# Splitting the attention weights token-major and turning them by DMA, in a fused attention and mixture-of-experts kernel

## What was changed

P stays token-major while it is split: GpSimd normalises it (cross first), ScalarE writes the upper fp16 half of P from SBUF into a new buffer psrc, and VectorE the lower half; then one DMA per step, issued by SyncE, transposes all 20 blocks of 128x128 (both halves of self, and the cross blocks with the upper and lower half side by side) into pT. TensorE's ten transposes of P per step are gone. The cross product goes to bank T1 instead of VB, with two matmuls of 512 columns instead of six of 256. The projection of the context moves from bank A1 to T0. The readers on ScalarE are split into smaller pieces, and the order of work on TensorE, ScalarE, VectorE and GpSimd is new, as are many of the waits. The last ticks, in which the attention drains, follow the same pattern.

```diff
+PJ = HPG * ST
+PSELF = ST * PJ * P
+PCOLS = 2 * PSELF + 2 * PJ * SC
+PX0 = 2 * PSELF // P
...
-        prob = sb("prob", [P, 2, HPG * ST, S], F32)
-        probx = sb("probx", [P, 2, HPG * ST, SC], F32)
+        prob = sb("prob", [P, 2, ST, PJ, P], F32)
+        probx = sb("probx", [P, 2, PJ, SC], F32)
         nmx = sb("nmx", [P, 2, 8], F32)
         lsum = sb("lsum", [P, 2, 8], F32)
         rl = sb("rl", [P, 2, 8], F32)
-        pT = sb("pT", [P, 2, 5, HPG * S], F16)
+        psrc = sb("psrc", [P, 2, PCOLS], F16)
+        pT = sb("pT", [P, 2, PCOLS // P, P], F16)
...
+            def flip(n):
+
+                p = n % 2
+                done(sp, d_pl, n); done(sp, d_plx, n)
+                done(sp, mm_xo, n - 2)
+                sp.dma_start_transpose(pT[:, p, :, :], psrc[:, p, :]).then_inc(ld_pT[p], 16)
...
+            for n in range(1, STEPS - 4):
+                flip(n)
...
-                def transpose_p(n, p, k):
-                    o, s = (T0, mm_p0) if k == 0 else (T1, mm_p1)
-                    if k == 0:
-                        done(pe, g_norm, n)
-                        if live(n + 2):
-                            done(pe, d_qxT, n + 2)
-                        else:
-                            done(pe, d_px, n - 1)
-                    elif live(n + 2):
-                        done(pe, a_kT, n + 2)
-                    else:
-                        done(pe, d_p1, n - 1)
-                    for j in range(HPG * ST):
-                        last = nc.tensor.transpose(o[:, j * P:(j + 1) * P], prob[:, p, j, k * P:(k + 1) * P], idt[:, :])
-                    last.then_inc(s, 1)
...
-                def transpose_px(n, p):
-                    done(pe, d_p0, n)
-                    for h in range(HPG):
-                        both = probx[:, p, h * ST:(h + 1) * ST, :].rearrange("p t c -> p (t c)")
-                        last = nc.tensor.transpose(T0[:, h * P:(h + 1) * P], both, idt[:, :])
-                    last.then_inc(mm_px, 1)
...
+                def pv_core(n, p, vg):
+                    pe.wait_ge(ld_pT[p], (b * (G // 2) + (g - 4) // 2 + 1) * 16)
+                    done(pe, a_core, n - 1)
...
+                        hi, lo = (pT[:, p, k * 2 * PJ + t * PJ:k * 2 * PJ + (t + 1) * PJ, :].rearrange("p j s -> p (j s)")
+                                  for k in range(2))
+                        last = split3(VB[:, :], v_hi[:, vg, t, :], v_lo[:, vg, t, :], hi, lo,
                                       start=(t == 0), stop=(t == ST - 1))
                     last.then_inc(mm_core, 1)
 
-                def pv_cross(n, p, vg, t):
-
-                    if t == 0:
-                        done(pe, d_px, n)
-                        done(pe, a_core, n)
+                def pv_cross(n, p, vg):
+                    if live(n + 3):
+                        done(pe, a_kT, n + 3)
                     else:
-                        done(pe, mm_xo_half, n)
-                    r = slice(t * SC, (t + 1) * SC)
-                    o = VB[:, :].rearrange("p (h t s) -> p h t s", h=HPG, t=ST)[:, :, t, :]
-                    hi, lo = (pT[r, p, 4, i * HPG * P:(i + 1) * HPG * P] for i in range(2))
-                    split3(o, vx_hi[r, vg, :], vx_lo[r, vg, :], hi, lo).then_inc((mm_xo_half, mm_xo)[t], 1)
+                        done(pe, a_xo, n - 1)
+                    both = pT[:, p, PX0:PX0 + PJ, :].rearrange("p j s -> p (j s)")
+                    nc.tensor.matmul(T1[:, :], vx_hi[:, vg, :], both, start=True, stop=False)
+                    nc.tensor.matmul(T1[:, :], vx_lo[0:SC, vg, :], both[0:SC], start=False, stop=True).then_inc(mm_xo, 1)
...
                 if live(n0): project_q(n0, 0)
-                if live(n0 - 5): pv_cross(n0 - 5, par(5), (g - 5) % G, 1)
-                if live(n0 - 1): transpose_q(n0 - 1, par(1), 0)
                 if live(n0 - 1): transpose_q(n0 - 1, par(1), 1)
                 if live(n0): project_q(n0, 1)
+                if live(n0 - 1): transpose_q(n0 - 1, par(1), 0)
+                if live(n0): project_x(n0)
                 if live(n0): project_kv(n0)
-                if live(n0 - 3): transpose_p(n0 - 3, par(3), 0)
-                if live(n0): project_x(n0)
+                if live(n0 - 2): scores_cross(n0 - 2, par(2))
                 if live(n0 - 1): transpose_k(n0 - 1, par(1))
-                if live(n0 - 2): scores_cross(n0 - 2, par(2))
-                if live(n0 - 4): pv_core(n0 - 4, par(4), (g - 4) % G)
-                if live(n0 - 3): transpose_p(n0 - 3, par(3), 1)
-                if live(n0 - 3): transpose_px(n0 - 3, par(3))
-                if g == FRONT_G and live(n0):
-                    done(pe, d_vx, n0)
+                if live(n0 - 4): pv_core(n0 - 4, par(4), group(4))
+                if g == FRONT_G:
+                    done(pe, a_q1, n0)
                     done(pe, fr_z2, b + 1)
                     transpose_tokens(z, fr_T)
-                if g == TAIL_G and live(n0) and live(b - 1, B):
-                    done(pe, d_vx, n0)
+                if g == TAIL_G and live(b - 1, B):
+                    done(pe, a_q1, n0)
                     done(pe, ta_z, b - 1)
                     transpose_tokens(zf, ta_T)
-                for h in range(HPG):
-                    if live(n0 - 1): scores_self(n0 - 1, par(1), h)
+                if live(n0 - 1): scores_self(n0 - 1, par(1), 0)
+                if live(n0 - 4): pv_cross(n0 - 4, par(4), group(4))
+                if live(n0 - 1): scores_self(n0 - 1, par(1), 1)
                 if isinstance(n0, int) and n0 == LAGS:
                     pe.wait_ge(ld_wp, 16)
-                if live(n0 - LAGS): project_out(n0 - LAGS, par(LAGS), (g - LAGS) % G)
-                if live(n0 - 4): pv_cross(n0 - 4, par(4), (g - 4) % G, 0)
+                if live(n0 - 5): project_out(n0 - 5, par(5), group(5))
...
-                def high_p(n, p, k):
-
-                    o, s, r = ((T0, mm_p0, a_p0), (T1, mm_p1, a_p1), (T0, mm_px, a_px))[k]
-                    done(act, s, n)
-                    done(act, mm_xo if k == 2 else mm_core, n - 2)
-                    n_ = HPG * P if k == 2 else HPG * S
-                    nc.scalar.activation(pT[:, p, 4 if k == 2 else k, 0:n_], o[:, 0:n_], ACT.Copy, scale=PSCALE).then_inc(r, 1)
...
+                def turned(n, p, lag):
+                    if live(n - 2):
+                        act.wait_ge(ld_pT[p], half(lag) * 16)
+
+                def high_px(n, p, lag):
+                    done(act, g_normx, n)
+                    turned(n, p, lag)
+                    nc.scalar.activation(pair(p)[:, :, 0, :], probx[:, p, :, :], ACT.Copy, scale=PSCALE).then_inc(a_phx, 1)
+
+                def high_p(n, p, lag):
+                    done(act, g_norm, n)
+                    turned(n, p, lag)
+                    nc.scalar.activation(psrc[:, p, 0:PSELF], prob[:, p, :, :, :].rearrange("p k j s -> p (k j s)"), ACT.Copy,
+                                         scale=PSCALE).then_inc(a_ph, 1)
+
...
-                if live(n0): read_q(n0, par(0), 0)
-                if live(n0 - 5): scale_out(n0 - 5, par(5), 1, (g - 5) % G)
-                if live(n0): read_q(n0, par(0), 1)
+                if live(n0 - 5): scale_out(n0 - 5, par(5), 1, group(5))
+                if live(n0): copy_q(n0, par(0), 0)
+                if live(n0): square_q(n0, par(0), 0)
+                if live(n0): square_q(n0, par(0), 1)
+                if live(n0 - 3): high_px(n0 - 3, par(3), 3)
+                if live(n0): copy_q(n0, par(0), 1)
                 for k in preps[:-1]:
                     high(k)
                 for k in preps[-1:]:
                     scale(k)
-                if live(n0): read_kv(n0, par(0))
-                if live(n0 - 3): high_p(n0 - 3, par(3), 0)
-                if live(n0): read_x(n0, par(0))
+                if live(n0): square_x(n0, par(0))
+                if live(n0): high_vx(n0)
+                if live(n0): square_k(n0, par(0))
+                if live(n0): copy_k(n0, par(0))
+                if live(n0 - 3): high_p(n0 - 3, par(3), 3)
                 if live(n0 - 1): key_maps(n0 - 1, par(1))
                 if live(n0 - 2): exp_cross(n0 - 2, par(2))
-                if live(n0 - 4): scale_out(n0 - 4, par(4), 0, (g - 4) % G)
-                if live(n0 - 3): high_p(n0 - 3, par(3), 2)
-                if live(n0 - 3): high_p(n0 - 3, par(3), 1)
-                if g == FRONT_G and live(n0):
+                if live(n0): high_v(n0)
+                if live(n0 - 4): scale_out(n0 - 4, par(4), 0, group(4))
+                if live(n0): copy_x(n0, par(0))
...
-                def low_p(n, p, k):
-
-                    o, s, r = ((T0, a_p0, d_p0), (T1, a_p1, d_p1), (T0, a_px, d_px))[k]
-                    n_ = HPG * P if k == 2 else HPG * S
-                    hi, lo = (pT[:, p, 4, 0:n_], pT[:, p, 4, n_:2 * n_]) if k == 2 else (pT[:, p, k, :], pT[:, p, ST + k, :])
-                    done(dve, s, n)
```

(107 more changed lines are left out.)

274 lines of the change are left out of this document (145 added, 129 removed).

## What the kernel has to compute

```python
def _gqa(q, k, v):
    scale = 1.0 / np.sqrt(q.shape[-1])
    scores = jnp.einsum('bsghd,btgd->bghst', q, k) * scale
    p = jax.nn.softmax(scores, axis=-1)
    return jnp.einsum('bghst,btgd->bsghd', p, v)
...
core = _gqa(q, k, v).reshape(b, s, nh * d)        # 256 tokens x 256 keys
xout = _gqa(qx, kx, vx).reshape(b, s, nh * d)     # 256 tokens x 64 keys
cat = jnp.concatenate([core, xout], axis=-1)
catq = _div_clamp_fp8(cat, proj_smooth)
return jnp.einsum('bsi,oi->bso', catq, wproj) * (proj_in_scale * proj_w_scale)
...
x = x + jnp.tanh(g_xattn[0]) * _L0_xattn_ref(...)
x = x + jnp.tanh(g_ffn[0]) * _L0_ffn_ref(...)
```

## Baseline

| | before |
|---|---|
| measured, median of 3 | 1148.11 us |
| the profiled execution: its own time, span | 1149.74 us, 1147.9 us |
| busy, share of the span: PE, DVE, ACT, POOL | 91%, 79%, 67%, 61% |
| busy in 400 to 500 us: PE, PEld, DVE, ACT, POOL | 95.05, 73.56, 90.55, 81.37, 71.52 us |
| granted TensorE clock in 400 to 500 us | 1.00 |
| busy in 1000 to 1148 us (feed-forward): PE, DVE, ACT, POOL | 142.55, 46.09, 37.44, 39.38 us |
| moved by DMA in 300 to 800 us | 1 GB/s and less |

### Its profile

One profiled execution on the slowest core, in us unless ns is written; L12 is line 12 of the kernel. 1 busy time (PEld: TensorE's weight loads), 2 busy tenths in 40 slices (PEclk: granted clock), 3 DMA queues, 4 the chain that ended last, 5 costly groups with the idle time before them and its releaser, 6 DMA issues.

```text
span 1147.9 us, 22622 instructions
## 1 busy us (share of the span) xinstructions
PE 1046.3 (91%) x7648; PEld 752.4 (66%) x7648; DVE 908.3 (79%) x1779; ACT 766.8 (67%) x2442; POOL 697.4 (61%) x533
## 2 busy tenths in 40 slices
PE   1557999999999999999999999999999999999998
PEld 1345677776776777677677767777776555555554
DVE  8898899998998999899899989989998683332332
ACT  3365878877887888788788878878887543222222
POOL 4676778677676857776686677768674242222222
PEclk9777899999999999999999999999999999999999
DMA  9321000000000000000000000000002110000000
GB/s 257 95 73 38 1 2 1 1 1 1 0 0 1 0 0 0 1 0 0 1 0 0 0 1 0 0 1 0 0 19 67 55 52 20 1 19 0 1 17 19
DMA packets 17409, 21.45 MB, mean 19 GB/s; under 512 B 1360, under 2 KB 15024, under 8 KB 17344
## 3 DMA queue, kind: packets, MB, share of 16 engines
q1 hardware_dynamic: 13232, 18.67, 5.1%
q0 software_dynamic: 4112, 2.10, 1.3%
HBM read 20.76 MB, written 2.10 MB: 20 GB/s over the span
## 4 chain that ended last, share of the span: by engine, by line
DVE 51%; issue 19%; PE 12%; ACT 12%; POOL 4%; DVEq 0%; DMA 0%; ACTq 0%; POOLq 0%
DVE yb L1044 8%; DVE nmx L987 8%; DVE pT L996 6%; DVE ss L1019 5%; POOL pT L1396 4%; ACT raw L689 4%; DVE var L1030 3%; DVE ss L1028 3%; ACT prob L730 3%; ACT yb L748 2%; DVE qT L1013 2%; DVE zq L904 2%; ACT sq L688 2%; PE S L338 2%; DVE yb L1041 2%
## 5 line engine op out<-in xcount | busy, mean ns | idle before, releaser
L1306 POOL TENSOR_TENSOR rstd<-var,mhalf 128x8 f32<-128x8 f32 (+1 forms) x128 | 174.4, 1362 | 204.9 <-DVE var L1023 200.8
L301 PE MATMUL A<-w_hi,xq 128*128 128x256 f16 (+1 forms) x1024 | 185.4, 250 | 41.3 <-ACT raw L689 22.2
L1358 POOL TENSOR_TENSOR raw<-raw,rstd 128x1024 f32<-128x1024 f32 (+1 forms) x128 | 185.0, 1445 | 10.0
L730 ACT ACTIVATE prob<-S,nmx 128x256 f32<-128x256 f32 x256 | 119.0, 470 | 105.6 <-DVE nmx L987 105.5
L302 PE MATMUL A<-w_lo,xq 128*128 128x256 f16 (+1 forms) x1024 | 182.0, 250 | 0.0
L1396 POOL TENSOR_TENSOR pT<-zq,pT 128x512 f16<-128x512 f32 (+1 forms) x56 | 65.3, 1167 | 174.4 <-ACT pT L834 164.4
L301 PEld LDWEIGHTS A<-w_hi,xq 128*128 128x128 f16 x1024 | 101.5, 99 | 65.0 <-issue 38.0
L839 ACT ACTIVATE qT<-A 128x512 f32<-128x512 f32 (+1 forms) x56 | 33.4, 596 | 147.6 <-PE A L295 147.6
L1346 POOL TENSOR_TENSOR prob<-prob,rl 128x1024 f32<-128x1024 f32 x64 | 121.2, 1894 | 16.4 <-DVE rl L1036 16.4
L328 PE MATMUL S<-kT,qT 128*128 128x256 f32 x512 | 124.9, 388 | 1.0 <-ACT kT L710 1.0
L987 DVE TENSOR_REDUCE nmx<-S 128x2 f32<-128x512 f32 (+1 forms) x192 | 113.8, 593 | 9.6 <-PE S L338 9.6
(11 more groups left out here) (186 smaller groups left out, 2823.8 us busy)
## 6 DMA issues: line engine op xcount, KB each, us to landing
stage<-wallT SPq DMA_DIRECT2D x8, 1024.0 KB, 4.8
wp<-wpT POOLq DMA_DIRECT2D x1, 2048.0 KB, 31.1
out<-v_lo SPq DMA_DIRECT2D x8, 256.0 KB, 2.2
xs<-x SPq DMA_DIRECT2D x1, 1792.0 KB, 21.5
sq<-w2s SPq DMA_DIRECT2D x7, 128.0 KB, 3.0
sq<-w1T SPq DMA_DIRECT2D x3, 256.0 KB, 2.8
sq<-w3T SPq DMA_DIRECT2D x3, 256.0 KB, 3.1
raw<-w1T SPq DMA_DIRECT2D x3, 256.0 KB, 2.8
```

Of the source, the lines that this page charges most:

```text
L301: nc.tensor.matmul(o, l, w_hi[:, c, col:col + n], start=(c == 0), stop=False)
L730: last = nc.scalar.activation(prob[:, p, j, :], o[:, t * S:(t + 1) * S], ACT.Exp, bias=nmx[:, p, j:j + 1], accum_out=lsum[:, p, j:j + 1])
L1306: return nc.gpsimd.tensor_tensor(dst, src, mhalf[:, 0:n], ALU.pow)
L1358: nc.gpsimd.tensor_tensor(raw[:, p, u, :], raw[:, p, u, :], rstd[:, p, u].rearrange("p (u o) -> p u o", o=1).to_broadcast([P, w, D]), ALU. ...
```

## Forecast, written ahead of the run

TensorE and VectorE were taken to bound the attention step together, with VectorE setting it after the change; 64 steps x 0.6 us gave 38 us less, the feed-forward part unchanged: 1110 us, range 1060 to 1175.

## Measured

New time over old: 0.9274, so faster.

| | before | after |
|---|---|---|
| measured, median | 1147.53 us (4 runs) | 1065.03 us (4 runs, 1060.97 to 1065.69) |
| ratio, 95% interval | | 0.9274 (0.9249 to 0.9298) |
| span of the profiled execution | 1147.9 us | 1059.2 us |
| one step, from the starts of GpSimd's multiplication of prob | 12.71 us | 11.18 us |
| last query projection starts | 862.4 us | 763.0 us |

The kernel is 82.5 us faster. The steps give back 64 x 1.53 = 98 us. The part behind the last projection grew from 285.5 to 296.2 us and takes about 11 us of that away again. The profiled execution of the kernel after took 1060.97 us, 4 us less than the median, so the two parts add up to some 5 us more than the 82.5.

The account below looks back on a forecast made before the run.

Parts of the forecast that it names:

- the looser waits of the new order: Attention step: named beside VectorE's 11.3 us as giving a step of 11.8 to 12 us, with no size of its own.
- The step before, taken as about 12.5 us: Attention part: one batch element and head group takes about 12.5 us, from 64 transposes of P in 100 us, eight per step.
- TensorE's relief: Attention step: ten transposes gone, counted 1.1 us, and cheaper cross product, 0.3 us; TensorE's demand falls from 11.9 to about 10.5.
- VectorE, said to stay at 11.3 us and to set the step at 11.8 to 12: Attention step: savings on PSUM reads offset by SBUF passes and waiting; VectorE stays near 11.3 us and sets the step.
- splitting of P: VectorE: three PSUM reads, 1.7 us a step, become SBUF passes of 1024 and 256 elements, about 1.5 us.
- The waiting behind GpSimd: VectorE's new passes have two SBUF inputs and can stand still behind GpSimd: 0.3 us more waiting expected.
- close limits: Attention part: TensorE busy 95% and VectorE 91%, neither with much idle time, so both bound the step together.
- The DMA, said to take 4 to 6 us and to be off the path: Turning 640 KB of P per step takes 4 to 6 us, with most of a step before the product needs it.
- The rival in which it sets the pace at 13 to 14 us a step: Turning DMA outlasts a step: 64 x 1 us more, about 1210 us; slower was given 0.25.

## Afterwards

### Why the prediction was wrong on the size

The forecast was 1110 us with a range of 1060 to 1175; the kernel took 1065.03 us. The direction was right and the time lies in the range, near its edge, but the gain was 82.5 us where 38 were forecast. That the direction was right is in part luck: the forecast counted the way of P through the DMA and TensorE's smaller work, and with these alone the kernel loses time.

**The main cause.** The new order of work, together with the new use of the PSUM banks and ScalarE's split reads, makes most of the gain. The DMA turn built into the kernel before, with the old order of work and the cross product in its old bank, took 1211.34 us, 64 us more than before. With the new order, banks and split reads it takes 1065.03 us, so these are worth 146 us on top of the DMA turn. With ten idle transposes, whose results nobody reads, put into TensorE's step of the kernel after, it took 1089.59 us, and 58 of the 82.5 us remained. The forecast had all this only as "the looser waits of the new order", without a term of its own.

What the order removes is read from the traces and not shown by a run of its own. In the kernel before, the chain of work that ended last was 51% VectorE. It went round once a step: ScalarE's exponentials, its reads of the next query projection, VectorE's sums of squares and its other pieces, among them a rounding of yb that stood behind GpSimd, then VectorE's maxima, for which ScalarE waited with the next exponentials (69.5 us between 200 and 700 us), while VectorE waited for ScalarE's reads (38.1 us). In some steps it also passed TensorE. In the kernel after, ScalarE's wait is 10.7 us, 0.24 us a step instead of 1.77, and the step fell by the same 1.53 us, from 12.71 to 11.18 us. The equal numbers prove nothing: ScalarE has 10.3 us of work a step in both kernels, so a shorter step must show as less idle time there, whatever shortened it. With GpSimd's two roots put first in the kernel before, the same wait fell by about 0.95 us a step and the step by 0.20 us only.

**The step before, taken as about 12.5 us.** It was read from 64 transposes in 100 us and is 12.71 us, measured over 46 steps. That alone leaves 13 us of the gain out of the sum of 64 steps.

**TensorE's relief, said to be 1.4 us of 11.9 a step.** The amount was right: 12.1 us fell to 10.6 (475.63 and 475.43 us busy in 500 us, over 39.3 and 44.7 steps). It was needed, as a step of 11.18 us has no room for 12.1 us of matmul spans, but by itself it gave nothing. With seven of the ten transposes left out of the kernel before, TensorE had 0.5 us a step less to do; it took 1145.84 us, 2.6 us less, and the step stayed the same. With ten idle transposes put into the kernel after, it took 24.6 us more. Putting back TensorE's old order of the first half of a step cost 38 us without one instruction more, and 74 us where the ten idle transposes were there too (1163.46 us). So the less room TensorE has, the more its order matters. In these last two runs TensorE waited for ScalarE to read the cross product out of its new bank, a wait that the kernel before does not have. So they show that the order has to fit the new banks, and not what held the kernel before.

**VectorE, said to stay at 11.3 us and to set the step at 11.8 to 12.** This is the step that failed. VectorE's time fell to 10.5 us in a step of 11.18 us, and only 15% of the chain that ended last in the whole execution runs through it, 41% through TensorE. Its splitting of P was sized well (1.22 and 0.42 us measured, 1.5 forecast). The waiting behind GpSimd, forecast to grow by 0.3 us, shrank by about 1.0 us a step: the rounding of yb fell from 1.60 to 0.58 us and the two variance operations by 0.35 us, while the conversions of the next batch element rose by 0.4 us (one of them from 576 to 1067 ns). But this is not the main cause either: with only GpSimd's roots put first, the kernel before had its rounding at 0.43 us and took 1139.61 us, 9 us less, and TensorE, busy for 481.73 us of 500, was the next limit. That the forecast took the two engines as close limits was right: the roots first and seven transposes fewer together gave 22 us, more than their 9 and 3. But they gave no more than 22.

The Trainium skill, "SBUF — State Buffer", section "SBUF: two separate sides", states that VectorE and GpSimd share a port pair that is locked for a whole instruction, not divided. The trace before agrees: from 200 to 700 us the rounding took 2.00 us in 29 steps, 0.43 us in the 10 others and nothing between, and one multiplication of GpSimd, behind which it stands, takes 1.90 to 2.15 us. GpSimd's roots are an exception in these traces: beside them the splitting of P, with two inputs in SBUF, kept its 1.21 to 1.23 us.

**The DMA, said to take 4 to 6 us and to be off the path.** It landed 4.9 us after its issue, and no wait for it is among those of the steady stretch. One 1.3 us wait of TensorE for it shows in the drain. The rival in which it sets the pace at 13 to 14 us a step did not come true. The trace shows up to 218 GB/s while it moves; the Trainium skill, "DMA: Bandwidth & Descriptors", section "Latency and other measured facts", gives an effective 261 GB/s for a transposing DMA in one kernel, so this one is below that.

**What was left out.** The end: the stretch behind the last projection grew from 285.5 to 296.2 us. There TensorE waited up to 4.3 us at a time for ScalarE's and VectorE's last pieces. And not every new piece of order helps: with GpSimd's old order put back into the kernel after it took 1034.29 us, 31 us less, a step of 10.50 us, with TensorE busy for 497.64 us of 500. In the kernel after, GpSimd does its roots first and then its multiplications in a row, and VectorE's conversions of the next batch element stand behind them, 1067 ns each instead of 408. VectorE's copy of the queries comes behind these conversions, and TensorE waits for it, 20.2 us of 500 and up to 2.3 us at a time; with GpSimd's old order that wait is 1.1 us. The chain of the kernel after passes these conversions. The queries' multiplication also no longer waits behind the keys' root; what that gave of the 31 us was not separated.

**What stays open.** How the 146 us divide among ScalarE's order, VectorE's order, the split reads and the sharing of T0, T1 and VB was not tried, and neither was the new order with the old way of P. Putting cross scores and query transposes of TensorE in a looser order, on the DMA turn with the other old orders, gave 7 us. The DMA turn alone was built in one arrangement only, and TensorE's granted clock was 0.96 in it and 1.00 in the kernels before and after, so a part of its loss can lie in the arrangement or in the clock.

### What to carry to other kernels

When every in-order engine is at 80 to 95%, follow the chain of waits round one step before summing the work of the busiest engine: a relief of 0.5 us a step on TensorE, which was 95% busy but mostly beside that chain, gave 2.6 of 1148 us. A cheaper path for the data may even lose (1211 us here) until the order and the banks fit it. Do not take one engine's wait that shrinks as much as the step for the cause: where its work stays the same, it must. Try each engine's new order back by itself; of the two tried here one was worth 38 us and the other cost 31 us.

### What the runs showed of the hardware that was not expected

- Which VectorE instruction stands behind GpSimd is a matter of phase. The 128x1024 rounding took 428 ns with GpSimd's roots first and 1599 ns on average without, and then the conversions took 826 instead of 576 ns.
- GpSimd's roots do not hold VectorE up as its multiplications do. In the kernel after, the splitting of P, with two inputs in SBUF, took 1206 to 1226 ns in all 54 steps seen, and in the timeline it lies within two roots; in the kernel before the three passes over yb took 0.41 to 0.43 us beside a root. The lines after, start and us:

```profile
506.82 3.51 POOL L1342 TENSOR_TENSOR rstd<-var,mhalf 128x8 f32<-128x8 f32 x2 [1.42 <-DVE var L1051]
...
507.73 1.22 DVE L1014 SCALAR_TENSOR_TENSOR psrc<-prob,psrc 128x1024 f16<-128x1024 f32 x1
```

- A transposing DMA of 640 KB from SBUF to SBUF every 11.18 us kept the 16 DMA engines busy 32% of the time. ScalarE's work came to 10.3 us a step without and with it, and VectorE's maxima (128x512 from PSUM) took 681 ns before and 687 after.
